# Decoder layer on eight cores: attention steps of 64 rows of two heads, with block-diagonal queries

## The chip, the cores and the metric

One Trainium2 chip, all eight cores (two dies of four). Each core works on two of the sixteen batches by itself; no data go between cores. The time of a run is that of the slowest core, in device microseconds. A core has TensorE (matmuls into PSUM), VectorE, ScalarE, GpSimd and the DMA engines; each engine runs its own list of instructions in order and waits on semaphores.

## The reference

A pre-norm decoder layer on x (16, 512, 256), 16 heads of 16: self-attention with relative positions, attention over a context of 64 rows, and a feed-forward part with ternary weights. The change lies in the self-attention:

```python
rel_pos = arange(L)[None, :] - arange(L)[:, None] + (MAX_LEN - 1)     # MAX_LEN = 256; indices past the table are clamped
rel_k = relative_k[rel_pos]; rel_v = relative_v[rel_pos]
scores = einsum('bhld,bhrd->bhlr', Q, K) * scale
scores = scores + einsum('bhld,lrd->bhlr', Q, rel_k)
attn = softmax(scores, axis=-1)
out = einsum('bhlr,bhrd->bhld', attn, V)
out = out + einsum('bhlr,lrd->bhld', attn, rel_v)
```

The term Q · rel_k depends on the difference of column and row only. A row of the "offsets" Q · table holds it for all differences; shifted by one column from row to row, it becomes the term that is added to the scores.

## The kernel before, in words

Three phases follow each other with a meeting of all engines between them: projections of the first batch (`project_phase`), attention (`attention_phase`), and the rest (`rest_phase`: output projection, cross-attention, feed-forward).

In the attention a **step** is 128 rows (a quarter `lb` of a batch) of one head `h`; there are 64 steps per batch, `STEPS`, heads inside quarters, 128 in all. The queries of a head are kept as a high and a low half of their bits, so a head has 64 partitions in `q_st`: even heads lie on partitions 0 to 63, odd heads on 64 to 127 (`row_half`). What one step goes through:

1. TensorE, L892: offsets = queries (weights, 64 rows) x `table`, up to 640 columns (`RW` = 512 + 128); `live(lb)` = 384, 512, 640, 640 of them differ, the rest repeat the last. Above 512 columns it takes two matmuls of 320.
2. ScalarE, L805 to L808: copies them out of PSUM into `offs`.
3. SyncE, L656: writes `offs` to a scratch in HBM. GpSimd, L679: reads it back with a row pitch that is one less, which makes the shift; the result lands in `bias`. For the first quarter only `moved` = 384 columns travel, and ScalarE fills the rest (L816).
4. TensorE, L903: scores = queries x keys, 512 columns, 64 rows.
5. VectorE, L725: adds `bias` and takes the row's minimum (signs are turned). ScalarE, L825: exponential, with `accum_out`, which leaves the row's sum in `sums`.
6. TensorE, L912: four transposes of the probabilities. VectorE, L743: copies them to `probs_turned`.
7. Later: values matmuls (L944, 32 columns of weights a head, of which 16 carry values) and matmuls with the relative values (L975), VectorE's products with a mask (L764), which L846 folds in; ScalarE copies the sums of a pair of quarters (L832), TensorE turns them back (L927), and VectorE multiplies by one over the sum (L751, L755).

The order is written out by hand: each engine runs a loop over `slot` and does in it the parts of several steps (`slot_work`): offsets of step `slot`, scores of step `slot - 7` (`LEAD`), transposes of step `slot - 9`, values and relative values of work item `slot - 25`. In TensorE's slot the order is: first offset part, score, second offset part, transposes, values, relative values. Values matmuls stand in 16 of 32 slots. In the first 16 slots TensorE also projects values, and queries and keys of the second batch (`FILL`). `ps_r`, for the offsets, and `ps_s`, for the scores, have one buffer each; a step's offsets wait for ScalarE's copy of the step before.

The second batch's queries and keys are loaded over the first's (L203, L614) during the last quarter of the first batch; TensorE waits for the queries (`q_loaded`) at the first step of each quarter.

## Time and profile before

| | |
|---|---|
| median of 3 runs (lowest, highest) | 460.26 us (460.01, 460.3) |
| the profiled execution | 456.96 us |
| its span on the slowest core, core 2 | 455.2 us |
| spans of all cores | 449.5 to 455.2 us |
| TensorE / VectorE / ScalarE busy | 413.6 / 307.0 / 265.1 us |
| first and last score matmul | 44.9, 313.2 us |

The rows of this document are of core 2. The projections take some 31 us, the attention's steps lie between there and 313 us, its last matmuls reach to 341 us, and the rest ends at 455 us. Rows with PE are TensorE's matmuls, PEld its weight loads, DVE is VectorE, ACT ScalarE, SP SyncE. A matmul's length is modelled and holds a latency that the next one overlaps; the time that one costs is read from start to start.

### The profile page before, as it was taken

Reading aid. Unit: us, or ns where it says so; the run is one execution under the profiler, and the core shown is the slowest. Engines: PE = TensorE matmul, PEld = TensorE weight load, DVE = VectorE, ACT = ScalarE, POOL = GpSimd, SP = SyncE. Lnnn points to the kernel's source line nnn. Section 1 sums busy time; section 2 is a strip of 40 time slices with the busy share of each in tenths; the row PEclk is TensorE's granted clock in tenths of the full one; section 3 lists DMA queues with packets and bytes.
Section 4 is the critical chain, followed back from the end, with each engine's and each line's share of the span. In section 5 each row is a group of like instructions: output and inputs, shape, how many; then the busy total and the mean of one; then the engine's idle time right before and its main releaser. Section 6 shows DMA issues by size and latency. Waiting matters only on the chain. (4 is left out here: it accounts for less than half of the span.)

```text
span 455.2 us, 11403 instructions; the slowest of 8 cores (449.5 to 455.2 us)
## 1 busy us (share of the span) xinstructions
PE 413.6 (91%) x4351; PEld 288.1 (63%) x4351; DVE 307.0 (67%) x784; ACT 265.1 (58%) x573; POOL 137.4 (30%) x193
## 2 busy tenths in 40 slices
PE   5887969999999969999999999999959969889897
PEld 5664545656667736666666667766638725567796
DVE  3752776676677836767787677866123989986882
ACT  2465869777677736778977667852006116664740
POOL 4242123221232212222233222320009706462440
PEclk9698995699999988999999999999997979999999
DMA  7957898999998999898999878973932000000002
GB/s 196 309 177 224 253 314 267 292 327 311 291 304 295 273 284 301 265 278 254 326 308 328 286 263 294 304 252 101 342 126 60 0 0 1 1 1 1 0 1 94
DMA packets 43559, 94.49 MB, mean 208 GB/s; under 512 B 6960, under 2 KB 15280, under 8 KB 43248
## 3 DMA queue, kind: packets, MB, share of 16 engines
q1 hardware_dynamic: 33488, 61.50, 38.3%
q0 software_dynamic: 10016, 32.25, 25.8%
q8 instruction: 35, 0.57, 0.5%
q14 instruction: 20, 0.16, 0.2%
HBM read 49.69 MB, written 43.78 MB: 205 GB/s over the span
## 5 line engine op out<-in xcount | busy, mean ns | idle before, releaser
L679 POOL DMA_DIRECT2D bias<-offset_scratch x128 | 68.8, 538 | 206.1 <-DMA offset_scratch<-offs 172.3
L725 DVE CUSTOM_DVE_ANT_0 bias<-ap_s,bias 128x512 f32<-128x512 f32 x128 | 87.8, 686 | 53.6 <-issue 48.0
L825 ACT ACTIVATE bias<-bias,a_low 128x512 f32<-128x512 f32 x128 | 92.4, 722 | 18.1 <-DVE a_low L725 17.8
L743 DVE COPY probs_turned<-ap_t 128x512 f32<-128x512 f32 x128 | 88.1, 689 | 5.6 <-PE ap_t L912 5.6
L912 PE MATMUL ap_t<-identity,bias 128*128 128x128 f32 x512 | 89.3, 300 | 0.0
L975 PEld LDWEIGHTS ap_rel<-probs_turned,rel_w 128*64 128x64 f32 x1792 | 62.7, 139 | 34.2 <-issue 31.2
L892 PE MATMUL ap_r<-table,q_st 64*128 64x320 f32 (+2 forms) x192 | 69.1, 413 | 14.0 <-ACT offs L806 7.1
L975 PE MATMUL ap_rel<-probs_turned,rel_w 128*64 128x64 f32 x1792 | 78.9, 230 | 0.4 <-DVE a_picked L764 0.4
L912 PEld LDWEIGHTS ap_t<-identity,bias 128*128 128x128 f32 x512 | 57.2, 148 | 30.0 <-issue 22.8
L903 PE MATMUL ap_s<-k_st,q_st 64*128 64x512 f32 x128 | 67.1, 524 | 0.0
L808 ACT ACTIVATE offs<-ap_r 128x640 f32<-128x640 f32 x64 | 44.9, 702 | 36.1 <-PE ap_r L892 28.5
L892 PEld LDWEIGHTS ap_r<-table,q_st 64*128 64x128 f32 x192 | 31.9, 191 | 30.2 <-ACT offs L806 13.3
L944 PE MATMUL ap_out<-probs_turned,values 128*32 128x256 f32 x512 | 41.6, 397 | 0.0
L806 ACT ACTIVATE offs<-ap_r 128x384 f32<-128x384 f32 (+1 forms) x64 | 34.6, 540 | 0.0
L805 ACT ACTIVATE offs<-ap_r 128x128 f32<-128x128 f32 x64 | 17.6, 274 | 27.1 <-PE ap_r L892 20.0
L764 DVE TENSOR_TENSOR a_picked<-ap_rel,group_mask 128x256 f32<-128x256 f32 x60 | 22.6, 418 | 15.8 <-PE ap_rel L975 15.8
L903 PEld LDWEIGHTS ap_s<-k_st,q_st 64*128 64x128 f32 x128 | 24.6, 192 | 0.7 <-issue 0.2
L825 ACT ACTIVATION_READ_ACCUMULATOR bias<-bias,a_low 128x1 f32 x128 | 24.1, 188 | 0.0
L1465 PE MATMUL c_psum<-bias,c_turned_q 128*128 128x512 f32 x32 | 17.7, 698 | 3.9 <-issue 3.9
L1164 POOL TENSOR_TENSOR c_probs<-c_probs,c_top 128x1024 f32<-128x1024 f32 x8 | 15.2, 1902 | 19.1 <-DVE c_top L1274 19.1
L944 PEld LDWEIGHTS ap_out<-probs_turned,values 128*32 128x32 f32 x512 | 10.3, 109 | 10.2 <-issue 9.9
L832 ACT ACTIVATE a_out_t<-ap_out 128x1024 f32<-128x1024 f32 x4 | 4.0, 1009 | 21.8 <-PE ap_out L846 21.8
(181 smaller groups left out, 609.4 us busy)
## 6 DMA issues: line engine op xcount, KB each, us to landing
offset_scratch<-offs SPq DMA_DIRECT2D x96, 320.0 KB, 5.4
bias<-offset_scratch POOLq DMA_DIRECT2D x96, 256.0 KB, 5.6
offset_scratch<-offs SPq DMA_DIRECT2D x32, 256.0 KB, 4.7
bias<-offset_scratch POOLq DMA_DIRECT2D x32, 192.0 KB, 5.2
rel_w<-in_table_v SPq DMA_DIRECT2D x8, 640.0 KB, 16.2
q_st<-q_scratch SPq DMA_DIRECT2D x16, 128.0 KB, 6.4
k_st<-k_scratch SPq DMA_DIRECT2D x16, 128.0 KB, 6.1
probs_t<-in_w SPq DMA_DIRECT2D x2, 1024.0 KB, 11.3
```

The lines of the kernel that those rows point to most:

```text
L679: pool.dma_start(bias[:, (STEPS * b + load) % BIAS_SLOTS, 0:moved(load // H)], bass.AP(offset_dram.tensor, offset_dram.offset + i * P * RW ...
L725: nc.vector.tensor_tensor_reduce(out=bias[:, place], in0=ps_s[:], in1=bias[:, place], scale=1.0, scalar=NEG, op0=ALU.add, op1=ALU.min, acc ...
L743: nc.vector.tensor_copy(probs_t[:, lb % 2, :, h], ps_t[:, n % 2].rearrange("p (c l) -> p c l", c=NT)).then_inc(t_copied, 1)
L764: ins = nc.vector.tensor_tensor(picked[:, m // 2 % 2, :, m % 2].rearrange("p h (g a i) -> p a g h i", a=TILES, i=TILE)[:, a], rel_at(m, last),
L806: ins = nc.scalar.activation(offs[:, (STEPS * b + r) % R_SLOTS, 0:n], ps_r[:, 0, 0:n], ACT.Copy)
L808: ins = nc.scalar.activation(offs[:, (STEPS * b + r) % R_SLOTS].rearrange("p (a n) -> p a n", a=2), ps_r[:, :, 0:RW // 2], ACT.Copy)
L825: nc.scalar.activation(bias[:, place], bias[:, place], ACT.Exp, bias=low[:, place:place + 1], scale=-1.0, accum_out=sums[:, lb, h:h + 1]). ...
L892: return nc.tensor.matmul(ps_r[:, part, 0:n], q_rows(r), table[row_half(h), at + part * n:at + (part + 1) * n], start=True, stop=True)
L903: nc.tensor.matmul(ps_s[:], q_rows(s), k_st[row_half(s % H), s % H // 2], start=True, stop=True).then_inc(s_psum, 1)
L912: ins = nc.tensor.transpose(ps_t[:, n % 2, c * P:(c + 1) * P], bias[:, (STEPS * b + t) % BIAS_SLOTS, c * P:(c + 1) * P], identity[:])
L944: ins = nc.tensor.matmul(ps_out[32 * j:32 * j + 32, q % 2, q // 2 * 2 * P:(q // 2 + 1) * 2 * P], values[:, b + 2 * pair // LBS, c, h * VPA ...
L975: ins = nc.tensor.matmul(rel_at(m, last)[rows, g % 4], rel_w[:, at:at + TILE].rearrange("p v d -> p (v d)"), probs_t[:, lb % 2, c, :, g * ...
```

## The change

A step is now 64 rows (a block, `HB`) of two heads: `step % H // 2` names the pair of heads, `step % 2` the upper or lower block of the quarter. There are still 64 steps a batch. Offsets need 512 + 64 = 576 columns; `live` is 320, 384, 448, 512 and then four times 576, `moved` goes in steps of 64, and three blocks of eight have a rest to fill.

The weights of offset and score matmuls are a tile of 128 x 128: partitions 0 to 63 hold the even head in columns 0 to 63, partitions 64 to 127 the odd head in columns 64 to 127, and the other two quarters are zero, so each head meets its own keys and its own copy of the table. A ring of 16 such tiles is zeroed once by GpSimd; VectorE copies the queries in, two copies for two steps, four slots ahead, and the first eight steps' at the end of the projections. The row's sum comes from a column of ones beside the values, so the exponential has no `accum_out`, and the reciprocal reads the turned output in PSUM.

```diff
+HB = P // 2
+BLOCKS = S // HB
+RW = S + HB
+TILE_SLOTS = 16
+TILES_AHEAD = 4
+TILES_FIRST = 8
...
+def make_tiles(nc, tiles, q_st, step, made):
+    for x in range(2):
+        half, block = slice(HB * x, HB * (x + 1)), block_of(step)
+        nc.vector.tensor_copy(tiles[half, step % TILE_SLOTS:step % TILE_SLOTS + 2, half],
+                           q_st[half, step % H // 2, block * HB:(block + 2) * HB].rearrange("p (a l) -> p a l", a=2)).then_inc(made, 1)
...
+            nc.gpsimd.memset(shared.tiles[:].bitcast(F32), 0.0).then_inc(tiles_zeroed, 1)
...
+            nc.gpsimd.memset(values[:].rearrange("p b t (h d) -> p (b t h) d", d=VPAD)[:, :, DK:DK + 1], 1.0).then_inc(v_zeroed, 1)
...
+            for step in range(0, TILES_FIRST, 2):
...
+                make_tiles(nc, shared.tiles, turned.q_st, step, shared.tile_made)
...
+def block_of(step):
+    return (2 * (step // H) + step % 2) % BLOCKS
+def live(block):
+    return min(RW, MAXLEN + NREL + 1 - (S - HB - block * HB))
+def moved(block):
+    return min(S, (live(block) - 1 + HB - 1) // HB * HB)
...
-                        pool.dma_start(bias[:, (STEPS * b + load) % BIAS_SLOTS, 0:moved(load // H)],
-                                       bass.AP(offset_dram.tensor, offset_dram.offset + i * P * RW + P - 1,
-                                               [[RW - 1, P], [1, moved(load // H)]])).then_inc(bias_loaded[i], 16)
+                        n = moved(block_of(load))
+                        pool.dma_start(bias[:, (STEPS * b + load) % BIAS_SLOTS, 0:n],
+                                       bass.AP(offset_dram.tensor, offset_dram.offset + i * P * RW + HB - 1,
+                                               [[HB * RW, 2], [RW - 1, HB], [1, n]])).then_inc(bias_loaded[i], 16)
...
-                for slot in range(STEPS):
-                    _, s, t, w = slot_work(slot)
+                for slot in range(-TILES_AHEAD, STEPS - TILES_AHEAD):
+                    (_, s, t, w), step = slot_work(slot), slot + TILES_AHEAD
+                    if step % 2 == 0 and not last and (b or step >= TILES_FIRST):
+                        if step % H == 0:
+                            need(dve, q_loaded[step // H], 4 * 16 * b, least)
+                        need(dve, s_psum, STEPS * b + step + 2 - TILE_SLOTS, STEPS * least + step + 2 - TILE_SLOTS)
+                        make_tiles(nc, shared.tiles, q_st, step, shared.tile_made)
...
-                        nc.vector.tensor_copy(probs_t[:, lb % 2, :, h], ps_t[:, n % 2].rearrange("p (c l) -> p c l", c=NT)).then_inc(t_copied, 1)
+                        nc.vector.tensor_copy(probs_t[:, lb % 2, :, h // 2 * 2:h // 2 * 2 + 2, rows],
+                                              ps_t[:, n % 2].rearrange("p (c x l) -> p c x l", c=NT, x=2)).then_inc(t_copied, 1)
...
-                        dve.wait_ge(exp_done, STEPS * b + H * (lb + 1))
-                        nc.vector.reciprocal(rinv[:, lb % 2], sums[:, lb % LBS]).then_inc(rinv_ready, 1)
+                        dve.wait_ge(o_psum, LBS * b + lb + 1)
+                        nc.vector.reciprocal(rinv[:, lb % 2], ps_t[:, n % 2].rearrange("p (h d) -> p h d", h=H)[:, :, DK]).then_inc(rinv_ready, 1)
                         dve.wait_ge(rinv_ready, LBS * b + lb + 1)
-                        dve.wait_ge(o_psum, LBS * b + lb + 1)
...
-                        nc.scalar.activation(bias[:, place], bias[:, place], ACT.Exp, bias=low[:, place:place + 1],
-                                             scale=-1.0, accum_out=sums[:, lb, h:h + 1]).then_inc(exp_done, 1)
+                        nc.scalar.activation(bias[:, place], bias[:, place], ACT.Exp, bias=low[:, place:place + 1], scale=-1.0).then_inc(exp_done, 1)
...
-                        if h == 0:
-                            need(pe, q_loaded[lb], 4 * 16 * b, least)
+                        if r % 2 == 0:
+                            pe.wait_ge(tile_made, STEPS * b + r + 2)
...
-                            return nc.tensor.matmul(ps_r[:, part, 0:n], q_rows(r), table[row_half(h), at + part * n:at + (part + 1) * n],
+                            return nc.tensor.matmul(ps_r[:, part, 0:n], tiles[:, r % TILE_SLOTS], table[:, at + part * n:at + (part + 1) * n],
                                                     start=True, stop=True)
...
-                        nc.tensor.matmul(ps_s[:], q_rows(s), k_st[row_half(s % H), s % H // 2], start=True, stop=True).then_inc(s_psum, 1)
+                        nc.tensor.matmul(ps_s[:], tiles[:, s % TILE_SLOTS], k_st[:, s % H // 2], start=True, stop=True).then_inc(s_psum, 1)
```

TensorE, one slot of the third quarter before (out, in, and the shape written; `ap_r` are offsets, `ap_s` scores, `ap_t` turned probabilities, `ap_rel` relative values):

```order
L892 MATMUL ap_r<-table,q_st 128x320
L903 MATMUL ap_s<-k_st,q_st 128x512
L892 MATMUL ap_r<-table,q_st 128x320
L912 MATMUL ap_t<-identity,bias 128x128 x4
L975 MATMUL ap_rel<-probs_turned,rel_w 64x64 x6
```

The same place now:

```order
L926 MATMUL ap_r<-table,query_tiles 128x288
L937 MATMUL ap_s<-k_st,query_tiles 128x512
L926 MATMUL ap_r<-table,query_tiles 128x288
L946 MATMUL ap_t<-identity,bias 128x128 x4
L1009 MATMUL ap_rel<-probs_turned,rel_w 64x64 x6
```

The order is the same; the weights come from the tiles (128 rows instead of 64), and the offset parts are 32 columns shorter.

VectorE at the end of the projections, now; L377 is the last copy of the spread heads, L226 the end of the phase:

```order
L377 CAST k_st<-pp_qk 128x512
L136 COPY query_tiles<-q_st 64x2x64 x8
L226 UNCONDITIONAL_BRANCH
```

Before, nothing stood between the copy and the end of the phase.

VectorE in two slots of the attention, now (L762 is the score's reduction, L781 the copy of the probabilities, L802 the mask products):

```order
L136 COPY query_tiles<-q_st 64x2x64 x2
L760 MEMSET a_carrier 128x1
L762 ISA bias,a_low<-ap_s,bias 128x512
L762 ISA a_low 128x1
L781 COPY probs_turned<-ap_t 128x4x2x64
L802 TENSOR_TENSOR a_picked<-ap_rel,group_mask 128x4x16x4 x2
```

Two copies stand ahead of the reduction in every other slot; the rest is as before.

## Rows read from the trace of the kernel before

**Rows 1.** The page: busy time of TensorE, and DMA in 40 slices.

```profile
PE 413.6 (91%) x4351; PEld 288.1 (63%) x4351; DVE 307.0 (67%) x784; ACT 265.1 (58%) x573; POOL 137.4 (30%) x193
...
DMA  7957898999998999898999878973932000000002
```

**Rows 2.** Windows: stretch, length, busy PE, PEld, DVE, ACT, POOL; clock, DMA share, GB/s.

```profile
249.00:281.00 32.00, 32.00 (x471) 21.61 (x467) 21.93 (x68) 21.72 (x45) 8.03 (x15) 1.00 0.85 283
```

**Rows 3.** Waits: engine and line, whom for; us in total, times, longest.

```profile
DVE bias L725 <- issue: 48.0, 62, 2.3
...
POOL table L291 <- ACT table L381: 13.6, 1, 13.6
...
DVE a_carrier L723 <- DMA bias<-offset_scratch: 7.7, 6, 4.0
...
DVE bias L725 <- DMA bias<-offset_scratch: 3.8, 6, 1.0
```

**Rows 4.** Timeline of a one-part slot: start, length, engine; idle before in brackets.

```profile
202.01 0.18 PEld L892 LDWEIGHTS ap_r<-table,q_st 64*128 64x128 f32 x1
...
202.02 0.18 PEld L903 LDWEIGHTS ap_s<-k_st,q_st 64*128 64x128 f32 x1
...
202.44 0.42 PEld L912 LDWEIGHTS ap_t<-identity,bias 128*128 128x128 f32 x4 [0.24 <-issue]
...
204.22 0.18 PEld L892 LDWEIGHTS ap_r<-table,q_st 64*128 64x128 f32 x1
```

**Rows 5.** Timeline of a two-part slot without values matmuls.

```profile
271.29 0.18 PEld L892 LDWEIGHTS ap_r<-table,q_st 64*128 64x128 f32 x1
...
271.39 0.19 PEld L892 LDWEIGHTS ap_r<-table,q_st 64*128 64x128 f32 x1
...
271.77 0.42 PEld L912 LDWEIGHTS ap_t<-identity,bias 128*128 128x128 f32 x4 [0.19 <-issue]
...
272.09 0.69 DVE L725 CUSTOM_DVE_ANT_0 bias<-ap_s,bias 128x512 f32<-128x512 f32 x1
...
272.70 0.69 DVE L743 COPY probs_turned<-ap_t 128x512 f32<-128x512 f32 x1
...
272.98 0.18 PEld L892 LDWEIGHTS ap_r<-table,q_st 64*128 64x128 f32 x1
```

**Rows 6.** Timeline of value projections (256 columns), and the chain: 512-column matmuls.

```profile
32.13 0.28 PE L193 MATMUL ap_out<-w_hi,xt_lo 128*128 128x256 f32 x1
...
32.25 0.28 PE L193 MATMUL ap_out<-w_lo,xt_hi 128*128 128x256 f32 x1
...
430.00 7.34 PE c_psum L1512 x32
```

**Rows 7.** Timeline: transposes behind a score, and a 128-row matmul behind them.

```profile
48.93 0.42 PEld L912 LDWEIGHTS ap_t<-identity,bias 128*128 128x128 f32 x4 [0.24 <-issue]
...
49.32 0.20 PEld L184 LDWEIGHTS ap_out<-xt_hi,w_hi 128*128 128x128 f32 x1
```

**Rows 8.** Lines by form: busy us, mean ns; idle before.

```profile
L764 DVE TENSOR_TENSOR a_picked<-ap_rel,group_mask 128x256 f32<-128x256 f32 x60 | 22.6, 418 | 15.8 <-PE ap_rel L975 15.8
...
L1207 DVE TENSOR_SCALAR c_gelu<-probs_t,c_minus_edge 128x2048 f32<-128x2048 f32 x2 | 2.5, 1266 | 0.0
```

**Rows 9.** Timeline of the meeting between projections and attention.

```profile
30.23 0.69 DVE L357 CAST k_st<-pp_qk 128x512 fp32r<-128x512 f32 x1 [0.21 <-PE pp_qk L409]
...
31.54 0.18 PEld L892 LDWEIGHTS ap_r<-table,q_st 64*128 64x128 f32 x1 [1.77 <-issue]
```

**Rows 10.** Timeline of the attention's end: the reciprocal.

```profile
339.29 0.24 DVE L751 RECIPROCAL a_rinv<-a_sums 128x16 f32<-128x16 f32 x1
```

**Rows 11.** Timeline at the change of batches, TensorE's weight loads.

```profile
167.44 0.28 PEld L892 LDWEIGHTS ap_r<-table,q_st 64*128 64x128 f32 x1 [4.53 <-issue]
...
174.53 0.18 PEld L892 LDWEIGHTS ap_r<-table,q_st 64*128 64x128 f32 x1
```

**Rows 12.** Timeline at half clock, TensorE's weight loads.

```profile
72.27 0.28 PEld L892 LDWEIGHTS ap_r<-table,q_st 64*128 64x128 f32 x1 [0.33 <-ACT offs L806]
```

More of the change, by code:

```diff
@@ L130, in __init__ @@
         sb = lambda name, shape, dt=F32: ctx.enter_context(nc.sbuf_tensor(name, shape, dt))
+        self.tiles = sb("query_tiles", [P, TILE_SLOTS, P], F32R)
+        self.tile_made = ctx.enter_context(nc.semaphore("tile_made"))
         self.group_mask = sb("group_mask", [P, TILES, TILE])
@@ L357, in _ @@
                 nc.vector.tensor_copy(spread_to(n), spread_bank(n)).then_inc(spread_kept[1], 1)
+            dve.wait_ge(tiles_zeroed, 1)
+            for step in range(0, TILES_FIRST, 2):
+                pair = step // 2
+                dve.wait_ge(spread_kept[pair % 2], pair // 2 + 1)
+                make_tiles(nc, shared.tiles, turned.q_st, step, shared.tile_made)
         @block.scalar
@@ L411, in _, with rests @@
                 ins.then_inc(spread_psum, 1)
-def live(lb):
-    return min(RW, MAXLEN + NREL + 1 - (S - P - lb * P))
-def moved(lb):
-    return min(S, (live(lb % LBS) - 1 + P - 1) // P * P)
+def block_of(step):
[4 more added lines that the diff above has]
+    return min(S, (live(block) - 1 + HB - 1) // HB * HB)
+WITH_REST = [step for step in range(STEPS) if moved(block_of(step)) < S]
+def rests(step):
+    return sum(1 for other in WITH_REST if other <= step)
 def past_table(lb, c):
@@ L501, in attention_phase @@
                                                           shared.values)
+        tiles, tile_made = shared.tiles, shared.tile_made
         carrier = sb("carrier", [P, 2])
@@ L563, in rel_at @@
             return ps_rel[:, m % 2]
-        def row_half(h):
-            return slice(64 * (h % 2), 64 * (h % 2) + 64)
-        def q_rows(step):
-            h, lb = step % H, step // H % LBS
-            return q_st[row_half(h), h // 2, lb * P:(lb + 1) * P]
         def start_last_loads(sp):
@@ L735, in body @@
                         lb, h, n = t // H, t % H, turn("p", t)
+                        rows = slice(h % 2 * HB, (h % 2 + 1) * HB)
                         dve.wait_ge(t_psum, STEPS * b + t + 1)
@@ L798, in body @@
                         need(act, r_written[before % RD_SLOTS], 16 * (STEPS // RD_SLOTS * b + turns), STEPS // RD_SLOTS * least + turns)
-                        if 0 <= before < H and moved(0) < S:
-                            act.wait_ge(rest_filled, H * b + before + 1)
-                        n = live(r // H)
+                        if before in WITH_REST:
+                            act.wait_ge(rest_filled, len(WITH_REST) * b + rests(before))
+                        n = live(block_of(r))
                         if n <= S:
-                            end = moved(r // H) + P
+                            end = moved(block_of(r)) + HB
                             nc.scalar.activation(offs[:, (STEPS * b + r) % R_SLOTS, n:end], ps_r[:, 0, n - 1:n].to_broadcast([P, end - n]), ACT.Copy)
@@ L810, in body @@
                     m = slot - 2
-                    if moved(m // H) < S and there(m, first, last):
+                    if moved(block_of(m)) < S and there(m, first, last):
                         act.wait_ge(r_copied, STEPS * b + m + 1)
                         need(act, t_psum, STEPS * b + m - BIAS_SLOTS + 1, STEPS * least + m - BIAS_SLOTS + 1)
-                        n = live(m // H % LBS)
-                        nc.scalar.activation(bias[:, (STEPS * b + m) % BIAS_SLOTS, moved(m // H):S],
-                                             offs[:, (STEPS * b + m) % R_SLOTS, n - 1:n].to_broadcast([P, S - moved(m // H)]), ACT.Copy).then_inc(rest_filled, 1)
+                        n, end = live(block_of(m)), moved(block_of(m))
+                        nc.scalar.activation(bias[:, (STEPS * b + m) % BIAS_SLOTS, end:S],
+                                             offs[:, (STEPS * b + m) % R_SLOTS, n - 1:n].to_broadcast([P, S - end]), ACT.Copy).then_inc(rest_filled, 1)
                     if first:
@@ L881, in body @@
                     if there(r, first, last):
[L883 to L885 removed]
+                        if r % 2 == 0:
+                            pe.wait_ge(tile_made, STEPS * b + r + 2)
                         need(pe, r_copied, STEPS * b + r, STEPS * least + r)
[L887 to L889 removed]
+                        at = S - HB - block_of(r) * HB
+                        parts = 1 if live(block_of(r)) <= S else 2
+                        n = live(block_of(r)) // parts
                         def offset_part(part):
[L892 removed]
+                            return nc.tensor.matmul(ps_r[:, part, 0:n], tiles[:, r % TILE_SLOTS], table[:, at + part * n:at + (part + 1) * n],
                                                     start=True, stop=True)
```

11 lines of the change are left out of this document (3 added, 8 removed).

## Prediction

> **What bounds the kernel now.** I read the page's first two parts first [rows 1]: TensorE is busy 91% of the 455.2 us span, and the DMA slices stand at 8 and 9 tenths through most of the attention stage. Two things could therefore set the pace of the attention stage, and the windows decide between them [rows 2]: in 249 to 281 us TensorE is busy 32.00 of 32.00 us at full clock while the DMA engines are at 0.85. The waits view agrees [rows 3]: VectorE stands 48.0 us before L725 with nothing to blame but the program in front of it (it waits for scores), and its waits for the bias transfer come to only 7.7 + 3.8 us. So TensorE's own instruction stream sets the time of a step (I call one pass of its loop a slot), and DMA adds a few stalls. A steady slot takes 2.21 us with values matmuls (202.01 to 204.22 [rows 4]) and 1.69 without (271.29 to 272.98 [rows 5]). The exceptions are read in the timeline. At the change of batches TensorE sits idle for 4.53 us, begins a slot at 167.44 and the next but one at 174.53 [rows 11]: with the usual 2 x 2.21 for these two, 7.2 us are lost there. And around 72 us, where the clock is granted at half (a weight load takes 0.28 us instead of 0.18), each slot holds a wait of 0.33 us for ScalarE's copy of the offsets [rows 12].
>
> **The main term: two matmuls that now share the array will stand in a row.** In a slot of today the weights of the offset matmul and of the score matmul are loaded at 202.01 and 202.02, both 64 rows tall, one on the lower and one on the upper half of the array (seven steps apart, so always of opposite parity), and the transposes' weights follow at 202.44 [rows 4]. 384 + 512 columns are done 0.43 us after the first load began. That is the time of 512 columns alone, as the back-to-back rows show [rows 6]: 32 full-height matmuls of 512 columns take 7.34 us, 0.23 each, and one of 256 columns takes 0.12 (32.13 to 32.25), so a column costs 0.43 ns and a matmul some 0.01 us more. With the 0.10 us by which a second load follows the first on the same rows [rows 5], 0.10 + 0.23 leaves 0.10 us in which the array empties before the taller load. One behind the other, 896 columns would have needed 0.17 us more. Where the offsets come in two parts (640 columns) the same stretch is 0.48 us [rows 5]. The transposes' first weights then cost another 0.06 that nothing covers (an estimate from [rows 7], where 0.39 us hold that load and three steps of some 0.11).
>
> After the change both matmuls use all 128 rows, so the 512 score columns come behind the offset columns. What is given back: offsets shrink (blocks of 320, 384, 448, 512 and four of 576 columns, against 384, 512, 640, 640), and the transposes are 128 rows tall like the matmul ahead of them. What equal shape is worth is seen where L184 follows four transposes [rows 7]: its load has no idle time before it, while the transposes behind the 64-row score sit 0.24 us. So I count no emptying and no uncovered load there.
>
> From the first load to the transposes' first column, before: 0.43 + 0.06 = 0.49 (one part), 0.48 + 0.06 = 0.54 (two). After, 0.10 + offsets + 0.23: offsets of 320 columns 0.15, 384 0.175, 448 0.20, 512 0.23, twice 288 0.27; in sum 0.48, 0.505, 0.53, 0.56, 0.60. Difference: mean 0.00 for rows 0 to 127 of a batch, +0.055 for 128 to 255, +0.06 for the two upper quarters. Per batch 16 x 0.00 + 16 x 0.055 + 32 x 0.06 = 2.8 us, 5.6 us for both. In the last seven slots only a score is left: 0.49 becomes 0.10 + 0.23 = 0.33, seven times -0.16, -1.1 us. Net **+4.5 us**, since TensorE has no idle time in these slots that could take it. In the half-clock stretch the offsets' columns take twice as long, and so do the load and the emptying that fall away; the difference is at most 0.25 us a slot and lies inside the 0.33 us wait on ScalarE: nothing, as long as that wait is there.
>
> The Trainium skill, TensorE: Matmul & The Clock Gate, Part 3, says that a weight load overlaps matmuls in flight only where the row group differs. By that, the loads of scores, second offset parts and transposes would come uncovered after the change, since all would use all rows. The trace speaks against it: L1512 needs 0.23 us for 512 columns of 128 rows with a new load each time, no more than the columns at 0.43 ns. What the uncovered load of the transposes alone would cost is worked out from rows among the rivals.
>
> **VectorE's new copies.** 128 copies of 64 x 128 elements. No row shows one. From below: L1207 moves 2048 elements within SBUF in 1.27 us [rows 8], 0.6 ns each, so 0.08 us. From above: L764 with 0.418 us for 256 columns [rows 8] and L743 with 0.69 for 512 [rows 5] fall by 1.06 ns a column, to 0.28 us for 128. I take 0.18. The Trainium skill, VectorE: DVE Perf Modes, in the section on the TRN2 errata, gives 58 cycles + half the elements at 0.96 GHz for an fp32 copy within SBUF, which is an estimate of 0.13 us; by it the start below would cost 1.0 us.
> Eight copies stand behind VectorE's last spread (30.23 + 0.69 us), and all engines meet after it: TensorE's first load is at 31.54 [rows 9]. I read VectorE as the last to arrive, so 8 x 0.18 = **+1.4 us** (0.6 to 2.2). The other 120, 21.6 us, are issued ahead of L725 in every other slot. Behind them queue that slot's score reduction and the probability copy. Cover: the 48.0 us that VectorE waits for scores. In slots without values matmuls VectorE has little room: L743 begins 0.61 us after L725 and takes 0.69 [rows 5], two products of L764 (at most 2 x 0.418) come every fourth slot, against 1.69. So I bound the cost there by 0 and 3 us and take 0. Of GpSimd's two new fills one lies under its 13.6 us wait for the table [rows 3], the other behind it, small and without a reader before the first values: nothing.
>
> **The end.** The reciprocal, 0.24 us [rows 10], was done while waiting for the turned output; now it stands behind that, for both halves of the last pair, and the next transposes wait for the first: 2 x 0.24 = **+0.5 us**.
>
> **ScalarE.** 128 accumulator reads go, and 64 columns of each large copy. ScalarE has idle time in every slot of the full-clock stretch, so nothing; eight more fills of the bias tail a batch stand in that idle time too.
>
> **DMA.** Per batch, writes fall from 16 x (512 + 3 x 640) = 38,912 columns to 8 x (384 + 448 + 512 + 5 x 576) = 33,792, reads from 30,720 to 29,696: together 8.8% fewer bytes at the same number of transfers. What it can buy is stalls: between 0 and 11.5 us (all VectorE's waits for the bias [rows 3]). The nearest row is the change of batches, 7.2 us lost with the clock's fall behind it. In that quarter the traffic of a slot falls by 5.6% only and the key and query loads stay; I take somewhat under half, **-3.0 us**.
>
> **Sum.** 4.5 + 1.4 + 0.5 - 3.0 = +3.4 us. The profiled execution took 456.96 us, so 460.4; it is 3.3 us under the median of the runs, 460.26, on which I put the forecast: **463.7 us**.
>
> **Rivals.**
> Faster: the DMA queue sets more than TensorE shows. For it: DMA slices at 8 and 9 tenths, and a stall that drags half clock behind it. If all 11.5 us of waits for the bias go, 6.4 - 11.5 = -5.1, 455 us; it is a gain from a relief of 6.4 us upward. Against it: TensorE at 32.00 of 32.00 while the queue works.
> Slower and far: equal shape doesn't cover the transposes' load behind an offset or score matmul (the trace has the other order, transposes ahead [rows 7]). They then wait as they do now, 0.10 + 0.06 us, in 121 slots, +19 us: 483. Against it: [rows 6, 7].
> Slower and near: VectorE becomes the bound in slots without values. At 0.28 us a copy two such slots cost it 2 x 1.30 + 0.42 + 0.56 = 3.58 against TensorE's 2 x 1.75; with the mask product late as well, 3 us, and 2.2 at the start: 467.5 us. It decides from about 0.24 us a copy.
>
> **Chances.** Forecast (461.2 to 466) 0.50; faster rival 0.22; uncovered loads 0.05; VectorE rival 0.13; cancelling to within 0.2% (0.9 us, about what a measurement of this kernel can tell from no change) 0.10. So faster by over 0.2% 0.24, within 0.2% 0.12, slower 0.64. Range 457.5 to 470 us: it leaves out the far rival and the outer half of the faster one.
>
> **What would show it.** After the change the profile should show, in 128-row slots, score weights loaded during the offset matmul, the score matmul beginning only after it, 0.60 us from the first load to the transposes where two parts stand, transposes without idle time ahead; steady two-part slots some 0.06 us longer; DMA slices a tenth lower; TensorE's first offset load near 32.9 us; the stall at the change of batches halved. A shorter steady slot, or transposes that still sit 0.2 us, would prove the main term wrong; copies above 0.24 us the VectorE term.

## The result, and the profile after

The changed kernel takes **537.48 us** (median of 4 runs, 533.45 to 537.87) against 460.28 for the kernel before beside it: ratio **1.1681 [1.1627, 1.1735]**, 77 us slower. The forecast was 463.7 with a range to 470. The profiled execution took 537.5 us, its slowest core is core 7.

The page of the changed kernel answers to [rows 1]: busy time of TensorE, the granted clock and the DMA engines in 40 slices, the count of packets, and the queue of GpSimd's transfers (packets, MB, share of 16 engines).

```profile
PE 443.4 (83%) x4351; PEld 325.6 (61%) x4351; DVE 335.7 (63%) x912; ACT 249.5 (47%) x461; POOL 171.9 (32%) x195
...
PEclk9879788789889999979987989889997697999999
DMA  7926776876776799876667676777476200000002
...
DMA packets 92199, 88.66 MB, mean 165 GB/s; under 512 B 56240, under 2 KB 68720, under 8 KB 91888
...
q0 software_dynamic: 58656, 31.66, 24.1%
```

TensorE's share of the span fell from 91% to 83%: it waits now. The DMA engines fell from 8 and 9 tenths to mostly 6 and 7. Fewer bytes move and the engines have more time, yet packets under 512 B rose from 6,960 to 56,240, all on GpSimd's queue, which only reads the biases back and stores the output (before it had 10,016 packets). Who waits for what answers to [rows 3]:

```profile
ACT bias L861 <- DVE a_low L762: 117.6, 93, 4.8
DVE a_carrier L760 <- DMA bias<-offset_scratch: 91.6, 56, 4.7
PEld ap_s L937 <- DVE a_low L762: 59.9, 41, 4.0
PE ap_s L937 <- DVE a_low L762: 52.5, 35, 3.7
```

And the DMA issues: KB each, median us from issue to landing.

```profile
offset_scratch<-offs SPq DMA_DIRECT2D x80, 288.0 KB, 7.1
bias<-offset_scratch POOLq DMA_DIRECT2D x80, 256.0 KB, 10.9
```

VectorE's wait for a read, ahead of the small fill (`a_carrier`) that opens its score reduction, was 7.7 us in all [rows 3]; now it is 91.6. What waits for VectorE follows: ScalarE for the exponentials, TensorE's scores for their buffer. A read of 256 KB lands after 10.9 us; in the kernel before the same row says 5.6. Writes went from 5.4 to 7.1, though each is smaller; with two reads (experiment 1) and with interleaved rows (experiment 3) they land after 5.7 and 5.0 us, so this is a consequence of the read. The path from a step's offsets to its biases goes through the scratch: ScalarE's copy 0.65, write 7.1, 0.3 until GpSimd begins to issue the read, read 10.9 (counted from the start of its issue, which takes 0.8), together 19.0 us, and the scores stand seven slots behind the offsets. 19.0 / 7 = 2.7 us a slot. Sixteen undisturbed slots took 2.11 each before (33.7 us from start to start of the score matmuls); now the same two stretches take 43.4 and 45.2 us, 2.7 and 2.8 a slot. Before, the path was 0.7 + 5.4 + 0.3 + 5.6 = 12.0 us against 7 x 2.11 = 14.8, so by the medians 2.8 us of lateness would have cost nothing. This change added 7.0.

One such stall in the timeline of the changed kernel:

```profile
266.33 0.06 DVE L760 MEMSET a_carrier<- 128x1 f32 x1 [4.14 <-DMA bias<-offset_scratch]
...
267.10 0.72 ACT L861 ACTIVATE bias<-bias,a_low 128x512 f32<-128x512 f32 x1 [4.16 <-DVE a_low L762]
267.12 0.27 PEld L937 LDWEIGHTS ap_s<-k_st,query_tiles 128*128 128x128 f32 x1 [3.81 <-DVE a_low L762]
...
269.74 0.29 PEld L926 LDWEIGHTS ap_r<-table,query_tiles 128*128 128x128 f32 x1
```

All three engines stand for 3.5 to 4.2 us until one read has landed.

Why a read is late shows where one is alone. The last three reads are issued by 382 us; from 387.5 us on only the last one is under way. Windows of the changed kernel (the last two columns are the DMA engines' share and GB/s), and of the kernel before while its last two reads are under way and nothing else is:

```profile
387.50:389.00 1.50, 1.50 (x23) 1.13 (x23) 1.17 (x5) 0.49 (x1) 0.00 (x0) 1.00 0.12 49
```

```profile
308.00:308.50 0.50, 0.50 (x11) 0.17 (x9) 0.50 (x3) 0.06 (x1) 0.00 (x0) 1.00 0.97 393
```

0.12 is 2 of 16 engines. In these 1.5 us the trace holds 18 packets of 4,096 B, 0.16 us each, and none that is smaller. Two engines move 49 GB/s, so 256 KB take 262,144 B / 49 GB/s = 5.4 us; at 393 GB/s they take 0.7. The difference, 4.7 us, is most of the 5.3 by which a read lands later. The source of the read has three levels now, `[[HB * RW, 2], [RW - 1, HB], [1, n]]`, and its slowest counts two blocks.

The Trainium skill, DMA: Bandwidth & Descriptors, section "Why a DMA increments its semaphore by 16 and not by 1", says that a transfer is spread over the largest number of engines up to 16 that divides the slowest dimension of both its patterns. The trace agrees: two blocks, share 0.12. I came to this only after the first two groups of experiments, which asked about the packets.

### The profile page after: what moved, and what is told of

Its sections match the earlier page's. It is cut to its first block and busy times, and to the rows that moved or that the text cites. A ratio compares the mean times of both kernels' runs of the same rounds, so it can differ in the third digit from the quotient of the medians.

```text
span 535.8 us, 11499 instructions; the slowest of 8 cores (522.2 to 535.8 us)
## 1 busy us (share of the span) xinstructions
PE 443.4 (83%) x4351; PEld 325.6 (61%) x4351; DVE 335.7 (63%) x912; ACT 249.5 (47%) x461; POOL 171.9 (32%) x195
## 2 busy tenths in 40 slices
DMA packets 92199, 88.66 MB, mean 165 GB/s; under 512 B 56240, under 2 KB 68720, under 8 KB 91888
## 5 line engine op out<-in xcount | busy, mean ns | idle before, releaser
L711 POOL DMA_DIRECT2D bias<-offset_scratch x128 | 101.1, 791 | 247.7 <-DMA offset_scratch<-offs 196.5
L937 PE MATMUL ap_s<-k_st,query_tiles 128*128 128x512 f32 x128 | 59.1, 462 | 52.7 <-DVE a_low L762 52.5
L762 DVE CUSTOM_DVE_ANT_0 bias<-ap_s,bias 128x512 f32<-128x512 f32 x128 | 88.3, 689 | 12.1 <-issue 9.0
L781 DVE COPY probs_turned<-ap_t 128x512 f32<-128x512 f32 x128 | 87.8, 687 | 1.5 <-PE ap_t L946 1.1
L926 PE MATMUL ap_r<-table,query_tiles 128*128 128x288 f32 (+2 forms) x192 | 77.4, 403 | 11.0 <-ACT offs L844 5.8
L946 PEld LDWEIGHTS ap_t<-identity,bias 128*128 128x128 f32 x512 | 68.3, 150 | 11.6 <-issue 3.6
L760 DVE MEMSET a_carrier<- 128x1 f32 x128 | 7.6, 59 | 107.1 <-DMA bias<-offset_scratch 91.6
L937 PEld LDWEIGHTS ap_s<-k_st,query_tiles 128*128 128x128 f32 x128 | 26.0, 203 | 63.8 <-DVE a_low L762 59.9
L846 ACT ACTIVATE offs<-ap_r 128x576 f32<-128x576 f32 x64 | 41.7, 651 | 32.9 <-PE ap_r L926 31.6
L926 PEld LDWEIGHTS ap_r<-table,query_tiles 128*128 128x128 f32 x192 | 38.4, 200 | 24.8 <-issue 6.2
L844 ACT ACTIVATE offs<-ap_r 128x320 f32<-128x320 f32 (+1 forms) x64 | 32.8, 513 | 0.0
L136 DVE CAST query_tiles<-q_st 64x128 fp32r<-64x128 f32 x128 | 30.3, 237 | 2.1
L802 DVE TENSOR_TENSOR a_picked<-ap_rel,group_mask 128x256 f32<-128x256 f32 x60 | 22.5, 417 | 13.1 <-PE ap_rel L1009 12.9
L843 ACT ACTIVATE offs<-ap_r 128x64 f32<-128x64 f32 x64 | 13.9, 217 | 19.4 <-PE ap_r L926 17.0
## 6 DMA issues: line engine op xcount, KB each, us to landing
bias<-offset_scratch POOLq DMA_DIRECT2D x80, 256.0 KB, 10.9
bias<-offset_scratch POOLq DMA_DIRECT2D x16, 224.0 KB, 10.2
```

Source lines behind the costliest of these rows:

```text
L136: nc.vector.tensor_copy(tiles[half, step % TILE_SLOTS:step % TILE_SLOTS + 2, half], q_st[half, step % H // 2, block * HB:(block + 2) * HB] ...
L711: pool.dma_start(bias[:, (STEPS * b + load) % BIAS_SLOTS, 0:n], bass.AP(offset_dram.tensor, offset_dram.offset + i * P * RW + HB - 1, [[HB ...
L762: nc.vector.tensor_tensor_reduce(out=bias[:, place], in0=ps_s[:], in1=bias[:, place], scale=1.0, scalar=NEG, op0=ALU.add, op1=ALU.min, acc ...
L781: nc.vector.tensor_copy(probs_t[:, lb % 2, :, h // 2 * 2:h // 2 * 2 + 2, rows], ps_t[:, n % 2].rearrange("p (c x l) -> p c x l", c=NT, x=2 ...
L844: ins = nc.scalar.activation(offs[:, (STEPS * b + r) % R_SLOTS, 0:n], ps_r[:, 0, 0:n], ACT.Copy)
L846: ins = nc.scalar.activation(offs[:, (STEPS * b + r) % R_SLOTS].rearrange("p (a n) -> p a n", a=2), ps_r[:, :, 0:RW // 2], ACT.Copy)
```

## The experiments

Each ratio is to the kernel before, timed on the same chip in the same group of runs.

**1. Is it the read at all?** Four kernels. `e1_two_reads`, one read for each block:

```diff
-  pool.dma_start(bias[:, place, 0:n], AP(..., [[HB * RW, 2], [RW - 1, HB], [1, n]])).then_inc(bias_loaded[i], 16)
+  for x in range(2):
+      pool.dma_start(bias[HB * x:HB * (x + 1), place, 0:n], AP(... + HB * x * RW, [[RW - 1, HB], [1, n]])).then_inc(bias_loaded[i], 16)
```

> The changed kernel, but each read of the biases is issued as two transfers, one for each block of 64 partitions, each a plain slanted pattern of 64 rows; nothing else differs. Theory A (the one read over two blocks of 64 rows is cut into tiny packets and lands late, 10.9 us against 5.6): packets under 512 B fall from 56,240 to about 7,000 to 9,000 (before 6,960), a read lands in 5 to 6.5 us, VectorE's 91.6 us wait for it falls below 20 us, and the time is 458 to 470 us. Theory B (the loss lies in the order of the two 128-row matmuls and in VectorE's copies, which make a loop of waits from scores to probabilities longer): the packets don't matter, 510 us or more. If both share the loss, between 475 and 505 us.

Measured: 1.0039 [0.9971, 1.0107], packets under 512 B 9,008. Reads of half the size land in 5.0 us. Theory B falls: with the new matmuls and copies in place, some 76 us are gone.

`e2_before_cut`, the kernel before with a read in two blocks:

```diff
-  [[RW - 1, P], [1, moved(load // H)]]
+  [[HALF * (RW - 1) + 4, 2], [RW - 1, HALF], [1, moved(load // H)]]
```

> The kernel before, its read of the biases written as two blocks of 64 rows with a step of 4 columns more between them, so that the pattern has three levels as in the changed kernel; the biases of rows 64 to 127 are therefore taken 4 columns off, and nothing else differs. Theory A: some 400 tiny packets a read, packets under 512 B rise from 6,960 to about 50,000 to 58,000, a read lands in 9 to 12 us, and the kernel before, with its old matmuls and no copies, slows to 510 to 550 us. Theory B: within 3 us of 460.

Measured: 1.1704 [1.1603, 1.1805], the whole loss, in a kernel that has nothing else of the change:

```profile
DMA packets 96295, 94.95 MB, mean 174 GB/s; under 512 B 59824, under 2 KB 68208, under 8 KB 95984
...
bias<-offset_scratch POOLq DMA_DIRECT2D x96, 256.0 KB, 11.1
```

`e3_two_writes`, one plain read again, with the second block written 64 columns to the left:

```diff
+PITCH = S + P
+  for x in range(2):
+      sp.dma_start(AP(..., offset + x * HB * (PITCH - 1), [[PITCH, HB], [1, n]]), offs[HB * x:HB * (x + 1), ..., 0:n])
-  [[HB * RW, 2], [RW - 1, HB], [1, n]]
+  [[PITCH - 1, P], [1, n]]
```

> The changed kernel with one plain slanted read of 128 rows: the rows of the scratch stand 640 columns apart and the second block of 64 rows is written 64 columns to the left, as two write transfers instead of one; the read and its data are otherwise as before. Theory A: packets under 512 B near 7,000 to 9,000, a read lands in 5 to 6.5 us, 456 to 468 us; beside the kernel with two reads it tells what a second transfer on SyncE's queue costs against one on GpSimd's. Theory B: 510 us or more.

Measured: 1.0034 [0.9987, 1.0081]; reads land in 5.2 us. A second transfer on either queue costs the same, as far as this resolves.

`e4_before_ones`, the column of ones alone: `accum_out` goes, the reciprocal reads the turned output.

> The kernel before with one part of the change alone: the softmax sums come from a column of ones in the values instead of ScalarE's accumulators (128 accumulator reads go, the reciprocal of the sums stands behind the turned output). Both theories: no part of the loss is here; ScalarE waits in every slot, so 460 to 462 us (0 to +1.0 from the reciprocals of the last pair and the first). If ScalarE's accumulator read lies in the loop from scores to transposes, up to 128 x 0.03 us less, 456 us.

Measured: 1.0021 [0.9976, 1.0066]. No loss is here, and no gain of 4 us.

**2. How does the read make it long?** `e5_lead9`: `LEAD = 7` becomes 9, nothing else.

> The changed kernel with its cut reads, but the scores run nine slots behind the offsets instead of seven; nothing else differs. The question is how the cut read makes a step long: some 19 us (copy of the offsets, write 7.1, issue 0.8, read 10.9 to landing) go from an offset to its score, and 19 / 7 = 2.7 us, the mean step of the changed kernel. Theory latency: the step falls towards 19 / 8 = 2.4 us, since a slot of the scratch comes back after eight steps, and the time to 495 to 515 us. Theory rate (the queue can't work off more of the small packets): the transfers only land later, the time stays within 8 us of 537.

Measured: 1.1362 [1.1312, 1.1413], 522.55 us, between the two theories. The control says why. `e8_two_reads_lead9` has the same lead with quick reads:

> The kernel with two reads, scores nine slots behind the offsets instead of seven. Its writes and reads take some 11 to 12 us to landing against 7 x 2.1 = 14.7 us of lead. If what remains of waits for biases (33.3 us idle ahead of VectorE's carrier in that kernel, part of it for transfers) costs time, more lead gives 2 to 5 us back, 457 to 461 us; the stall at the change of batches shrinks. If TensorE's stream alone sets it, the time stays within 2 us or rises by the two slots that the attention stage is longer (2 x 1.3 us, since the last slots hold few matmuls).

Measured: 1.0819 [1.0767, 1.0871]; both guesses missed by some 35 us. Its waits:

```profile
POOL bias L712 <- PE ap_t L947: 141.8, 104, 2.8
ACT bias L855 <- PE ap_t L947: 65.1, 40, 2.9
```

ScalarE's fill of a tail (here L855) is issued two slots after the offsets and needs the place that the transposes of eight steps earlier free, at nine slots of lead a slot too late. The lead itself had a price in those steps, so nine slots don't decide. `e11_lead8_bias9`, with `LEAD = 8` and `BIAS_SLOTS = 9`, has no such wait:

> The changed kernel as it is, but with the scores eight slots behind the offsets and nine places for biases instead of eight, so that ScalarE's fill of a tail doesn't wait for transposes that come later (with nine slots and eight places it did: the rows that have a fill slowed down, in the kernel with two reads as well). Theory latency (some 19 us from an offset to its score, whatever is in flight): a step falls from 19 / 7 = 2.7 to 19 / 8 = 2.4 us, sixteen steps from 43 to 38 us, 497 to 507 us in all. Theory throughput (two engines a read, queue full): sixteen steps stay at 42 to 44 us, 530 us or more.

Measured: 1.1161 [1.1088, 1.1233], 512.02 us, reads still at 10.8 us. One slot of lead took 25 us off. It is some 5 us above what latency alone predicts and far under what a full queue predicts. The two undisturbed stretches of sixteen steps came down from 45.1 and 42.7 us to 40.7 and 37.6 (medians of the eight cores; on the core of the profiled page both still took 43.1), where 19 / 8 us a step gives 38. So it is mostly lateness; what the queue adds to it by core isn't separated.

**3. Small packets or few engines?** `e6_one_write` puts a pattern of two blocks on the writes, on SyncE's queue, and leaves the read plain:

```diff
+  sp.dma_start(AP(..., [[HB * (PITCH - 1), 2], [PITCH, HB], [1, n]]), offs[:, ..., 0:n])
```

> The changed kernel with rows 640 columns apart and one plain read of 128 rows, and one write transfer with a destination of two blocks of 64 rows (three levels) on SyncE's queue, so the same kind of pattern as the cut read, on the other kind of queue and on the DRAM side of a write. Theory pattern (three levels are cut into tiny packets wherever they stand): packets under 512 B above 40,000 and 510 us or more. Theory queue (only the transfers that GpSimd issues are cut so): about 9,000 packets under 512 B, writes land in 5 to 6 us, 456 to 468 us.

Measured: 2.0793 [2.0695, 2.0892], 954.29 us. Neither theory holds: the packets stay few and large, and it is far slower than any other kernel here. From its page, and from its waits:

```profile
DMA  8233222322222223333322222222222222710001
...
DMA packets 41255, 88.20 MB, mean 93 GB/s; under 512 B 5168, under 2 KB 17584, under 8 KB 40944
```

```profile
POOL bias L713 <- DMA offset_scratch<-offs: 697.7, 127, 13.0
```

The DMA engines are at 2 and 3 tenths and everything waits for writes. Steps that write 288 KB follow each other every 6.5 us (sixteen in 103.3); two engines at 49 GB/s need 294,912 B / 49 GB/s = 6.0 us. So each write has two engines, and the next one doesn't use others meanwhile: from 250 to 700 us the trace has two or fewer of the writes' packets of 2,304 B in flight in 96% of the time. The reads of the changed kernel come every 2.7 to 2.8 us though one alone needs 5.4: they must overlap, and from 240 to 300 us more than two of their packets of 4,096 B are in flight in 54% of the time. (The same section of the Trainium skill says that hardware queues take the lowest-numbered engines and GpSimd's queue takes consecutive ones in turn; the two step times agree.) Small packets are not needed for the loss.

This made the theory of engines, and three kernels test it. `e9_interleaved` keeps three levels and swaps their order, by letting the rows of the two heads alternate on the partitions:

```diff
-  [[HB * RW, 2], [RW - 1, HB], [1, n]]
+  [[2 * RW - 1, HB], [RW, 2], [1, n]]
-  tensor_copy(tiles[half, step % TILE_SLOTS:step % TILE_SLOTS + 2, half], ...)
+  tensor_copy(tiles[half, step % TILE_SLOTS:step % TILE_SLOTS + 2].rearrange("p a (l x) -> p a x l", x=2)[:, :, x], ...)
-  ps_t[:, n % 2].rearrange("p (c x l) -> p c x l", c=NT, x=2)
+  ps_t[:, n % 2].rearrange("p (c l x) -> p c x l", c=NT, x=2)
```

> The changed kernel with the two heads' rows alternating on the partitions instead of standing in two blocks: the read is one transfer of three levels still, but its slowest level counts 64 rows and no longer 2 blocks; VectorE's query copies and probability copies step over two columns. Theory small packets: they stay (some 56,000 under 512 B), so 520 us or more. Theory engines (a transfer is spread over as many of the 16 DMA engines as divide its slowest level; the last read of the changed kernel, alone in 387.5 to 389.0 us, held a DMA share of 0.12, 2 of 16): 64 lets it use all 16, a read lands in 5 to 6.5 us and the time is 456 to 466 us, whatever the count of small packets.

Measured: 1.0026 [0.9992, 1.0060], 460.23 us. The read is one transfer of three levels still, and lands as before:

```profile
DMA packets 43047, 88.20 MB, mean 193 GB/s; under 512 B 6960, under 2 KB 19376, under 8 KB 42736
...
bias<-offset_scratch POOLq DMA_DIRECT2D x80, 256.0 KB, 5.6
```

`e10_before_cut16` and `e10_before_cut4`, the kernel before with 16 and with 4 blocks: `[[P // CUT * (RW - 1) + 1, CUT], [RW - 1, P // CUT], [1, n]]`.

> The kernel before, its read written as 16 blocks of 8 rows with one column more between blocks, so three levels with 16 in the slowest; the biases of the later blocks are therefore taken up to 15 columns off. Theory engines: all 16 DMA engines carry it, 458 to 464 us, the read lands in 5.5 to 6.5 us. Theory small packets: some 400 small packets a read as with two blocks, 520 us or more.

> The same with 4 blocks of 32 rows (biases up to 3 columns off). Theory engines: 4 DMA engines carry a read; its 64 packets of 4 KB at 0.16 us take 64 x 0.16 / 4 = 2.6 us instead of 5.1 with two engines and 0.6 with 16, so it lands in 7.5 to 9 us, and the path from offset to score, about 2 us longer than in the kernel before, stays just inside seven steps: 460 to 480 us. Theory small packets: 520 us or more, as with two blocks.

Measured: 16 blocks 1.0014 [0.9969, 1.0059], reads at 5.8 us; 4 blocks 1.0606 [1.0501, 1.0711], some 6 us over the forecast's upper end, and its page and landing:

```profile
DMA packets 66087, 94.69 MB, mean 197 GB/s; under 512 B 29616, under 2 KB 37936, under 8 KB 65776
...
bias<-offset_scratch POOLq DMA_DIRECT2D x96, 256.0 KB, 7.6
```

The landing is what four engines give: 5.6 + 2.7 - 0.7 = 7.6 us, since four move 98 GB/s. With 2, 4 and 16 blocks it is 11.1, 7.6 and 5.8 us. Why the time rose by 6%: the forecast left out that the writes land later too, after 6.4 us in this kernel's page instead of 5.4. The path is then 0.7 + 6.4 + 0.3 + 7.6 = 15.0 us, just over the 14.8 of seven slots. That would make a slot 2.14 us instead of 2.11, and the two undisturbed stretches took 36.5 and 35.9 us (medians of the cores), 2.2 to 2.3 a slot; that landings vary from step to step may be the rest, which isn't shown. What stays open: on GpSimd's queue small packets and few engines come together (412 more a read with two blocks, 176 with four, none with 16), so no run separates their own part there. They aren't pieces of the data: 49,152 more packets than in the interleaved kernel carry 0.46 MB more, 9 bytes each, while the biases travel in full in both. The trace bounds them: such a packet takes 9 ns, together some 3.7 us of engine time a read, against 64 x 0.16 = 10.2 us for the data, and the read that is alone from 387.50 us moves at 49 GB/s with none of them.

**4. The rest of the sum.** With the read spread, the three ratios put the change at +1.2 to +1.8 us (their intervals reach from -1.3 to +4.9), where the prediction's sum without a DMA gain says 6.4. `e7_half_rows` gives both matmuls of the kernel with two reads their 64 rows back (`tiles[row_half(r), ...]`, `table[row_half(r), ...]`, the same for the scores), `e15_interleaved_half_rows` does it to the interleaved one.

> The kernel with two reads, but offset and score matmul each use 64 rows of the array, one half or the other by the parity of their step, as before the change; the other head's half of the contraction is left out. It asks what the full-height matmuls cost. By the prediction's main term, 0.06 us a slot with two offset parts come back: sixteen steady slots fall from 34.7 to 33.7 us where offsets have two parts, the transposes' loads wait 0.15 to 0.25 us again, and the time is 3 to 6 us below the kernel with two reads. If the array's sharing is worth nothing, sixteen slots stay at 34.7 us and the time within 1 us.

> The kernel with interleaved rows, but offset and score matmul each use 64 rows of the array, one half or the other by the parity of their step; half of the contraction is left out. The kernel with two reads left open what the full-height matmuls cost in all: its sixteen steady steps came down from 34.7 to 33.4 us with half rows, its time not measurably. If the main term counts in full, 3 to 6 us less than with interleaved rows, 455 to 458 us. If what is gained in the steady steps is lost in the first hundred microseconds, where the clock falls to half, within 2 us of it, 459 to 462 us.

Measured: 1.0040 [1.0012, 1.0068] and 1.0017 [0.9980, 1.0055], no difference from their bases (1.0039 and 1.0026), though sixteen steady steps fell from 34.7 to 33.4 us in both. The windows 60 to 80 and 80 to 100 us show where it goes; the column of TensorE's clock stands ahead of the last two. Before, interleaved, and interleaved with half rows:

```profile
60.00:80.00 20.00, 15.98 (x68) 9.59 (x68) 13.93 (x43) 15.21 (x43) 5.27 (x10) 0.70 0.90 292
80.00:100.00 20.00, 19.45 (x182) 12.35 (x180) 14.00 (x43) 14.26 (x37) 4.90 (x10) 0.79 0.97 314
```

```profile
60.00:80.00 20.00, 15.72 (x80) 10.51 (x80) 18.04 (x61) 15.55 (x42) 6.42 (x11) 1.00 0.88 285
80.00:100.00 20.00, 17.62 (x196) 11.76 (x195) 14.66 (x49) 12.91 (x30) 4.70 (x8) 1.00 0.90 286
```

```profile
60.00:80.00 20.00, 18.11 (x89) 11.60 (x88) 17.57 (x58) 15.60 (x42) 5.39 (x10) 0.84 0.90 288
80.00:100.00 20.00, 20.00 (x132) 12.43 (x134) 14.71 (x47) 12.62 (x31) 5.76 (x10) 0.56 0.91 275
```

With 64-row matmuls TensorE is granted half clock for a part of this stretch, in the kernel before and in the one with half rows; with 128-row matmuls it keeps 1.00 on this core, though busy no longer (15.72 of 20 us against 15.98). Over the eight cores the clock is 0.66 to 0.83 and then 0.74 to 1.00 before, 0.91 to 1.00 and 1.00 interleaved, 0.61 to 0.84 and 0.55 to 0.90 with half rows. The means of the eight cores tell where the time goes, in one execution of each, to a microsecond or so. In the undisturbed steps (the third quarter and the second batch) half rows save 4.0 us against the interleaved kernel. They lose 2.6 from the first offset load to the 33rd score, a stretch that holds these windows, and 1.0 behind the last score. The kernel before, against the interleaved one, saves 2.6 in the undisturbed steps and loses 2.2 from the first offset load to the 33rd score (80.0 us against 77.8). With two reads and with two writes that stretch takes 80.3 and 81.1 us, at a clock of 0.74 to 1.00, so the higher clock alone isn't shown to give the 2.2. Why the clock holds, no run shows.

`e14_interleaved_two_first` sets `TILES_FIRST = 2` in the interleaved kernel:

> The kernel with interleaved rows, with two of VectorE's query copies ahead of the attention stage instead of eight. The prediction's start term: the other six, 6 x 0.25 us, move behind the meeting of the engines, where VectorE waits: 1 to 1.5 us less than the kernel with interleaved rows, the first offset load 1.5 us sooner after the last spread, about 459 us. If VectorE wasn't the last to arrive, no change.

Measured: **0.9939 [0.9907, 0.9970]**, 459.06 us against 462.01. This version is faster than the kernel before, if only by 0.3 to 0.9%. VectorE's last spread, its copies, and TensorE's first load, in the interleaved kernel and in this one:

```profile
28.98 0.69 DVE L377 CAST k_st<-pp_qk 128x512 fp32r<-128x512 f32 x1 [0.21 <-PE pp_qk L434]
29.59 1.99 DVE L136 CAST query_tiles<-q_st 64x128 fp32r<-64x128 f32 x8
32.20 0.29 PEld L926 LDWEIGHTS ap_r<-table,query_tiles 128*128 128x128 f32 x1 [3.69 <-DVE query_tiles L136]
```

```profile
29.59 0.69 DVE L377 CAST k_st<-pp_qk 128x512 fp32r<-128x512 f32 x1 [0.21 <-PE pp_qk L434]
30.20 0.47 DVE L136 CAST query_tiles<-q_st 64x128 fp32r<-64x128 f32 x2
31.74 0.29 PEld L926 LDWEIGHTS ap_r<-table,query_tiles 128*128 128x128 f32 x1 [2.61 <-issue]
```

From the spread's start to the first load it is 3.22 us and 2.15, so the start explains 1.07 us; the two kernels ran in different groups, and the rest of the distance between 1.0026 and 0.9939 is not explained.

`e13_interleaved_lead8`, the interleaved kernel with `LEAD = 8` and `BIAS_SLOTS = 9`:

> The kernel with interleaved rows, scores eight slots behind the offsets and nine places for biases. In that kernel the blocks of sixteen steps at the change of batches take 33.6 to 38.4 us by core against 32.5 to 34.7 undisturbed. If what is left there is lateness of transfers, a slot more of lead takes 2 to 4 us off and costs one slot of 1.7 us: 457 to 460 us. If it is queueing behind the key and query loads, lead buys nothing: 461 to 463 us.

Measured: 1.0087 [1.0056, 1.0118], 465.81 us, above both. Its sixteen steady steps take 35.5 to 35.7 us instead of 34.7. More lead doesn't help a kernel whose reads are in time; why a steady step got longer isn't settled.

## Why the prediction was wrong, point by point

**DMA: the step that failed.** It set the term at -3.0 us with bounds of 0 and -11.5, from "8.8% fewer bytes at the same number of transfers". The number was the same, the shape was not: each read had two engines where it had 16. The measured term is some +76 us (1.1681 against 1.0039 with nothing but the read changed). The wrong inference was to price a transfer by its bytes and to bound the term from one side only; no rival had a transfer that lands later, so the range ended at 470 us. No row of before showed a read with a pattern of three levels, so its cost was unknown in both directions, and the traffic's share of the DMA engines, 0.85, said nothing on how many of them one transfer gets. The DMA slices came out lower, as forecast, but by some two tenths and for another reason: a read kept two engines busy and the steps waited for it.

**The main term: right in the slot, wrong in the sum.** Freed of the late read, a steady two-part slot of the interleaved kernel reads, against [rows 5]:

```profile
272.18 0.19 PEld L926 LDWEIGHTS ap_r<-table,query_tiles 128*128 128x128 f32 x1
...
272.29 0.19 PEld L937 LDWEIGHTS ap_s<-k_st,query_tiles 128*128 128x128 f32 x1
...
272.66 0.49 PEld L946 LDWEIGHTS ap_t<-identity,bias 128*128 128x128 f32 x4
272.79 0.60 PE L946 MATMUL ap_t<-identity,bias 128*128 128x128 f32 x4
...
273.93 0.19 PEld L926 LDWEIGHTS ap_r<-table,query_tiles 128*128 128x128 f32 x1
```

The score's weights are loaded during the offset matmul, the transposes' without idle time ahead; from the first load to the transposes' first column 0.61 us (0.60 forecast), the slot 1.75 us against 1.69 (+0.06 forecast). So the rival of uncovered loads falls. The Trainium skill, TensorE: Matmul & The Clock Gate, Part 3, says that weight loads overlap matmuls in flight only where the row group differs, and elsewhere in the same part names the background weight buffer as a second way. Here loads of all 128 rows went in with no idle time ahead of them behind 128-row matmuls, so the first sentence alone doesn't hold for this trace, and the measurement decides. What failed is the clause on the half-clock stretch, "nothing": from the first offset load to the 33rd score the taller matmuls of the interleaved kernel gain 2.6 us over half rows, and 1.3 in the kernel with two reads, where the clause has no difference; with half rows the whole time didn't move.

**VectorE's copies.** 0.24 us each in the changed kernel (30.3 us for 128) and 0.23 in the interleaved one, inside the bounds of 0.08 and 0.28, above the 0.18 taken; the estimate of 0.13 by the Trainium skill, VectorE: DVE Perf Modes, in the section on the TRN2 errata, is further off. The same section adds that the formula's row under-predicts and that the measured fixed term is about 150 cycles; with it the estimate is 0.22 us, and the trace agrees. TensorE's first offset load, forecast near 32.9 us, is at 32.2 in the interleaved kernel, whose last spread began earlier too; from that spread on the interleaved kernel pays 3.22 - 1.31 = 1.9 us [rows 9] instead of 1.4, inside 0.6 to 2.2. In the slots they cost nothing that shows: the 1.75 us are filled by TensorE, so the VectorE rival falls too.

**ScalarE and the end.** The column of ones alone came out at 1.0021 [0.9976, 1.0066], which holds both "nothing" and the +0.5 us of the reciprocals; it doesn't tell them apart.

**The change of batches.** A relief was forecast by lighter traffic, the stall halved. From 160 to 180 us TensorE is idle for 3.1 us before and for 1.7 in the interleaved kernel (means of the eight cores), so there it came out about as forecast. With two reads it is 3.2 and with two writes 1.9, so the relief hangs on how the transfers are issued, and not on the bytes alone, which are the same in all three.

**The whole.** With a read that uses 16 engines the change comes out at 1.0026 to 1.0039, +1.2 to +1.8 us, where the sum said +3.4. In the interleaved kernel the 2.2 us gained ahead of the 33rd score, which the sum had at nothing, are about the difference; with two reads and two writes nothing is gained there, and what made their sum smaller isn't separated. That such a kernel would have landed inside the range doesn't mend the prediction: its own read cost 76 us.

## What to carry to other kernels

Before costing a transfer, read its access pattern from the outside in: the slowest level decides how many DMA engines carry it, and a block count of 2 there can take 14 of 16 away from the same bytes. Put the long dimension outermost (here by interleaving rows), or issue one transfer for each block. And where a write and a read run a fixed number of steps ahead, compare their time to landing with that lead: well under it lateness is free, beyond it every step pays, and at 15.0 us against 14.8 a kernel here already lost 6%.

## What was not expected of the hardware

- A two-block pattern costs more on SyncE's queue than on GpSimd's: 2.08 times the time of before with the writes so, 1.17 with the reads.
- GpSimd's queue adds 384 packets of some 9 bytes to such a read, and its issue takes 0.79 us instead of 0.54 (L711, 791 ns; L679, 538 before). With 16 or 64 in the slowest level there are no such packets, and the issue takes 0.52 and 0.59 us.
- With 128-row matmuls the granted clock of the interleaved kernel stayed at 0.91 to 1.00 on every core from 60 to 100 us, where 64-row ones had 0.55 to 0.90 in the same kernel. In the changed kernel, whose reads are late, it fell to 0.58 to 0.93 with 128-row matmuls as well.
